# Regrouping VectorE's small work in a graph-attention kernel: Newton rounds in one block, two long sums, all first statistics in unit 0

### What is the reference?

```python
def gat_layer(x, adj, W, a_self, a_neigh, b):
    feat = jnp.einsum('nf,hfo->hno', x, W)
    attn_self = jnp.einsum('hno,ho->hn', feat, a_self)
    attn_neigh = jnp.einsum('hno,ho->hn', feat, a_neigh)
    e = attn_self[:, :, None] + attn_neigh[:, None, :]
    e = jax.nn.leaky_relu(e, LRELU_ALPHA)
    e = e + MASK_VAL * (1.0 - adj)[None, :, :]
    alpha = jax.nn.softmax(e, axis=-1)
    out = jnp.einsum('hnm,hmo->hno', alpha, feat) + b[:, None, :]
    ...
    return jax.nn.elu(out)

# two layers per graph; adj is a layer norm
x = x + gat_two_layers(ctx_512, _layernorm(x, axis=-1), ...)
x = x + experts(_layernorm(x, axis=-1), ...)
```

### Which lines change?

The Newton rounds of a group of rows follow its statistics in one block instead of one round per tile. The eight sums over 128 x 512 become two over 128 x 2048, at tiles 21 and 23 instead of one at each of tiles 16 to 23. The first statistics of all graphs stand in unit 0 (tiles 8 to 19), with one deviation for graphs 1 to 3 at tile 20, ScalarE's square root at tile 22 and its inverse at tile 24; the Newton steps for graphs 2 and 3 in unit 1 fall away. GpSimd makes graph 1's mask from tile 25 instead of 22, and graph 2's from tile 40 instead of 64.

```diff
@@ GpSimd
-                    pool.wait_ge(wa1_ready, 2 * KC)
-                    pool.wait_ge(inverse_ready, 2)
+                    pool.wait_ge(wa1_ready, 2)
...
-                for g, a in ((1, 22), (2, 2 * R), (3, 3 * R + 8)):
+                for g, a in ((1, 25), (2, R + 8), (3, 3 * R + 8)):
@@ ScalarE
-                if r == 11:
+                if r == 22:
                     act.wait_ge(var_done, 2)
-                    nc.scalar.activation(rstd[:, NC:2 * NC], rstd[:, NC:2 * NC], ACT.Sqrt).then_inc(std_done, 1)
+                    nc.scalar.activation(rstd[:, NC:TT], rstd[:, NC:TT], ACT.Sqrt).then_inc(std_done, 1)
@@ VectorE
-            def sum_product(i):
-
-                k, n = i // 2, i % 2
-                dve.wait_ge(products_ready, i + 1)
-                nc.vector.tensor_reduce(out=wa[:, 1 + k, n * H:(n + 1) * H], in_=w1_products[:, n, k, :].rearrange("p (h o) -> p h o", h=H),
+            def sum_products(n):
+
+                if n == 0:
+                    dve.wait_ge(products_ready, 2 * KC)
+                nc.vector.tensor_reduce(out=wa[:, 1:1 + KC, n * H:(n + 1) * H], in_=w1_products[:, n, :, :].rearrange("p k (h o) -> p k h o", h=H),
                                         op=ALU.add, axis=AX.X, negate=True).then_inc(wa1_ready, 1)
...
-            def newton_first(a, b):
-
+            def normal_deviation(g):
+
+                a, b = NC * g, NC * (g + 1)
                 for t in range(a, b):
                     last = nc.vector.bn_aggr(mv[:, t, :], stats[:, t, :])
                 then(last)
...
-            def newton_round(a, b):
-
-                v, y, w = newton[:, 0, a:b], rstd[:, a:b], newton[:, 1, a:b]
-                then(nc.vector.scalar_tensor_tensor(w, y, -0.5, y, ALU.mult, ALU.mult))
-                then(nc.vector.tensor_tensor(w, w, v, ALU.mult))
-                then(nc.vector.scalar_tensor_tensor(y, w, 1.5, y, ALU.add, ALU.mult))
-
-            def later_deviation(n):
-
-                a, b = 2 * NC, TT
-                if n == 0:
-                    newton_first(a, b)
-                    then(nc.vector.tensor_scalar(minus_mean[:, a:b], mv[:, a:b, 0], -1.0, None, ALU.mult))
-                else:
-                    newton_round(a, b)
-                if n == 3:
-                    dve.sem_inc(inverse_ready, 1)
+                for _ in range(3):
+                    w = newton[:, 1, a:b]
+                    then(nc.vector.scalar_tensor_tensor(w, y, -0.5, y, ALU.mult, ALU.mult))
+                    then(nc.vector.tensor_tensor(w, w, v, ALU.mult))
+                    then(nc.vector.scalar_tensor_tensor(y, w, 1.5, y, ALU.add, ALU.mult))
...
                 if n == NC:
-                    newton_first(NC * g, NC * (g + 1))
-                if NC < n <= NC + 3:
-                    newton_round(NC * g, NC * (g + 1))
+                    normal_deviation(g)
...
-                if 8 <= r < 8 + NC:
+                if 8 <= r < 8 + TT - NC:
                     last = statistics(r - 4)
-                if r == 12:
+                if r == 20:
                     then(last)
-                    deviation(NC, 2 * NC)
-                if R + 2 <= r < R + 2 + 2 * NC:
-                    last = statistics(r - R - 2 + 2 * NC)
-                    if r == R + 1 + 2 * NC:
-                        then(last)
-                if 0 <= r - R - 12 < 8 and r % 2 == 0:
-                    later_deviation((r - R - 12) // 2)
-                if 16 <= r < 16 + 2 * KC:
-                    sum_product(r - 16)
+                    deviation(NC, TT)
+                if r in (21, 23):
+                    sum_products((r - 21) // 2)
                 if r == 25:
-                    dve.wait_ge(wa1_ready, 2 * KC)
+                    dve.wait_ge(wa1_ready, 2)
...
-                if r == 20:
-                    inverse_deviation(NC, 2 * NC, 2).then_inc(inverse_ready, 1)
+                if r == 24:
+                    inverse_deviation(NC, TT, 2).then_inc(inverse_ready, 1)
```

More of the change, by code:

```diff
@@ L1192, in _ @@
                 normal_statistics(LAST, c)
-            newton_first(LAST * NC, TT)
-            for _ in range(3):
-                newton_round(LAST * NC, TT)
+            normal_deviation(LAST)
             for c in range(NC):
```

### What does the profiler show before the change?

How to read it: one execution, slowest core, us unless ns; L and a number is a source line. 1 busy time by engine, 2 the same in 40 slices (tenths; PEclk the granted TensorE clock), 3 DMA queues, 4 the chain that set the end, 5 groups by cost and what they waited for, 6 DMA issues and landing times.

```text
span 1225.0 us, 26009 instructions
## 1 busy us (share of the span) xinstructions
PE 1166.3 (95%) x7702; PEld 1072.6 (88%) x7703; DVE 807.1 (66%) x1701; ACT 576.0 (47%) x1301; POOL 652.1 (53%) x778
## 2 busy tenths in 40 slices
PE   4898999999999999999999999999999999999994
PEld 2788999898999989999998989899989999999973
DVE  6789799989998796307979364453455555545551
ACT  3565578677756677434333353222333333333431
POOL 4673577557554656344554534454554545555553
PEclk8698999999999996999999999999999999999997
DMA  7211121221221241511211274654565666656643
GB/s 234 76 42 29 36 66 51 70 79 45 77 70 39 70 182 44 215 19 18 27 18 18 47 211 74 153 142 86 142 149 132 165 152 148 152 141 150 150 70 60
DMA packets 50465, 117.87 MB, mean 96 GB/s; under 512 B 10768, under 2 KB 11792, under 8 KB 50384
## 3 DMA queue, kind: packets, MB, share of 16 engines
q0 software_dynamic: 18608, 42.74, 19.7%
q1 hardware_dynamic: 31776, 74.10, 18.2%
HBM read 84.97 MB, written 31.85 MB: 95 GB/s over the span
## 4 chain that ended last, share of the span: by engine, by line
PE 77%; DVE 10%; issue 5%; POOL 3%; ACT 2%; DVEq 1%; DMA 1%; ACTq 0%; SPq 0%; POOLq 0%
PE o_ps L1455 14%; PE o_ps L1624 8%; PE o_ps L1625 7%; PE o_ps L1626 7%; PE tr_ps L1440 7%; PE f_ps L1639 5%; PE f_ps L1641 5%; PE f_ps L1640 5%; DVE attention L1024 2%; PE f_ps L1651 2%; PE tr_ps L1611 2%; PE tr_ps L1624 2%; PE tr_ps L1625 2%; PE tr_ps L1626 2%; ACT split L851 1%
## 5 line engine op out<-in xcount | busy, mean ns | idle before, releaser
L494 POOL TENSOR_SCALAR attention<-attention,mx 128x512 f32<-128x512 f32 x256 | 189.3, 742 | 173.7 <-DVE mx L1024 171.3
L1624 PE MATMUL o_ps<-split,xT_hi 128*128 (+1 forms) x696 | 232.7, 334 | 3.1 <-DVE xT_lo L1339 3.1
L1625 PE MATMUL o_ps<-split,xT_hi 128*128 (+1 forms) x696 | 225.3, 324 | 0.0
L1626 PE MATMUL o_ps<-split,xT_lo 128*128 (+1 forms) x696 | 224.2, 322 | 0.0
L644 POOL DMA_INDIRECT out_rows<-t_sb,sidx x71 | 119.9, 1689 | 171.1 <-DVE t_sb L1353 117.2
L708 ACT ACTIVATE attention<-tr_ps 128x512 f32<-128x512 f32 x256 | 152.4, 600 | 119.2 <-PE tr_ps L1440 117.3
L1013 DVE SCALAR_TENSOR_TENSOR f_ps<-f_ps,scol,t_sb 128x512 f32<-128x512 f32 x256 | 180.8, 752 | 12.9 <-ACT f_ps L701 7.3
L1440 PE MATMUL tr_ps<-ident,attention 128*128 128x128 f32 x1024 | 166.0, 287 | 15.6 <-POOL attention L494 10.2
L1335 DVE TENSOR_TENSOR hid<-sg,o_ps 128x352 f32<-128x352 f32 x71 | 36.9, 519 | 183.5 <-ACT sg L855 181.3
L1440 PEld LDWEIGHTS tr_ps<-ident,attention 128*128 128x128 f32 x1024 | 128.4, 161 | 19.2 <-POOL attention L494 16.0
L1455 PEld LDWEIGHTS o_ps<-feat_even,attention 128*128 128x128 f32 x1024 | 133.5, 200 | 11.4 <-issue 8.9
(11 more groups left out here) (253 smaller groups left out, 2185.6 us busy)
## 6 DMA issues: line engine op xcount, KB each, us to landing
w_stage<-in_experts SPq DMA_DIRECT2D x36, 704.0 KB, 5.6
t_sb<-t_rows SPq DMA_DIRECT2D x64, 256.0 KB, 3.2
w_stage<-in_experts SPq DMA_DIRECT2D x18, 768.0 KB, 6.6
x_sb<-in_x SPq DMA_DIRECT2D x4, 1024.0 KB, 7.8
out_rows<-x_sb SPq DMA_DIRECT2D x4, 1024.0 KB, 5.7
xn_rows<-x_sb SPq DMA_DIRECT2D x4, 1024.0 KB, 4.7
out_rows<-t_sb POOLq DMA_DIRECT2D x16, 256.0 KB, 4.1
out_rows<-t_sb,sidx POOLq DMA_INDIRECT x71, 4.9
```

What stands on the lines that cost most here:

```text
L494: nc.gpsimd.tensor_scalar(ring[:, r % RING, :], ring[:, r % RING, :], -1.0, mx[:, r % RING:r % RING + 1], ALU.mult, ALU.add).then_inc(shif ...
L1624: nc.tensor.matmul(bank, xT_hi[:, i, k, :], hi, start=(k == 0), stop=False)
L1625: nc.tensor.matmul(bank, xT_hi[:, i, k, :], lo, start=False, stop=False)
L1626: last = nc.tensor.matmul(bank, xT_lo[:, i, k, :], hi, start=False, stop=(k == KC - 1))
```

### How long did it take before?

| | |
|---|---|
| time, median of 3 | 1227.85 us (1224.56 to 1229.69) |
| profiled execution: time, span | 1226.73 us, 1225.0 us |
| busy, share of the span: TensorE, VectorE | 95%, 66% |
| ScalarE, GpSimd | 47%, 53% |
| mean granted TensorE clock | 0.968 |
| share of the chain that ended last: TensorE, VectorE | 77%, 10% |

### What happened to the run time?

The kernel now needs 0.84% less time.

| | before | after |
|---|---|---|
| time, median of 8 | 1226.82 us (1220.94 to 1229.69) | 1215.57 us (1213.72 to 1217.35) |
| ratio after / before | | 0.9916, 95% interval 0.9898 to 0.9935 |
| span of the profiled execution | 1225.0 us | 1213.8 us |
| VectorE busy | 807.1 us | 798.8 us |
| mean granted TensorE clock | 0.968 | 0.980 |

A forecast was written before the change was run, and what follows sets the result against it. In units 0 and 1 it took TensorE to be fed by VectorE, and late in unit 0 by GpSimd. Terms -4.1 - 1.2 - 0.5, about -6 us, gave 1222 us, range 1214 to 1231.

The forecast's parts named there:

- six statistics, 4.1 us, lie on the path of unit 1: Start of unit 1: six statistics at 0.69 us leave VectorE's path ahead of the subtraction TensorE awaits, winning 4.1 us.
- the lower clock wins 2.3 us, of which half counts: Unit 1 behind the idle time: three tiles' short matmuls avoid the lower clock, about 2.3 us, counted as 1.2.
- the Newton steps that vanish from unit 1 give nothing: Unit 1: removing the later graphs' Newton steps gives nothing, since TensorE bounds that stretch.
- unit 0 absorbs the addition within 1 us: Unit 0: eight added statistics, 5.5 us, and a longer deviation block fit VectorE's free time, within 1 us.
- feared waits: Unit 0: late square root and masks starve TensorE, its clock falls, 10 us added, 1232 to 1235 us; slower 0.12.
- the Newton block gives nothing: Later Newton block of three rounds: nothing, since TensorE is busy 35.00 of 35.00 us with score tiles buffered ahead.
- masks out of unit 2, 0.5 us: Unit 2: moving the masks out wins 0.5 us.

### Why was the prediction right, and which of its steps missed?

Places are told by attention's 256 tiles, 32 to a unit; where an execution stands at a tile is the start of VectorE's reciprocal that ends each head's four tiles, and distances are to the kernel before. A mix is the eight short matmuls of a tile. A turned tile is one that TensorE transposes for the next unit's preparation; VectorE's subtraction of it frees the bank for the next turn. A statistic is VectorE's layer-norm sum over one block of 128 rows, and the Newton rounds refine an inverse square root from such statistics.

**Main cause.** The kernel became 0.84% faster (10.3 us) mainly because VectorE's statistics no longer stand in front of the subtraction that TensorE waits for at the start of unit 1 (eight were moved, and six of them stood ahead of it). Before, TensorE sat idle for 3.56 us there and then worked at half clock until about 109 us. With those eight statistics alone moved to unit 0, the idle time went (0.55 us is the longest wait left), the granted clock stayed at 1.00, and tiles 28 to 63 took 6.4 us less, where the whole change won 6.7 us on the same tiles; the whole kernel gained 0.34% (4.2 us; interval 0.17 to 0.50%). With them left in the same unit but behind the four subtractions, it was 0.45% faster as well. The second cause is the block of Newton rounds in the last unit, which alone gave 0.23% (2.8 us).

**The step "six statistics, 4.1 us, lie on the path of unit 1": mechanism right, size close.** The idle time fell from 3.56 to 0.39 us, which is 3.2 us. A statistic takes 0.69 us by its own row, but starts follow each other closer than that, since instructions overlap at their ends (in the changed kernel one starts at 52.24 us and the next instruction at 52.84 us), so six of them are less than six durations.

**The step "the lower clock wins 2.3 us, of which half counts": too small.** It counted three mixes at 1.60 instead of 0.84 us (2.3 us) and left out the transposes and turns: one set at 1.09 instead of 0.63 us and three at 0.85 instead of 0.44 us, 1.7 us. The full clock stayed for the whole stretch, so all 4.0 us came, and not half of a part. With the 3.2 us that makes 7.2 us, near the 6.7 us that tiles 28 to 63 won. The granted clock shows it: 0.74 between 94 and 104 us before, 1.00 after. The two levels that the rows show, a mix at 1.60 and at 0.84 us, are the 1.2 and 2.4 GHz of the Trainium skill, "TensorE: Matmul & The Clock Gate", Part 1, which says that the gate follows how busy the array has been of late. By that rule an idle time can cost more than its own length, and the trace agrees for this one (3.56 us of idle time, 4.0 us lost in slow matmuls behind it).

**The step "the Newton steps that vanish from unit 1 give nothing": it held.** With the statistics alone moved and these steps kept in unit 1, the distance stays within 0.04 us from tile 39 to tile 63.

**The step "unit 0 absorbs the addition within 1 us": right in the sum as far as one execution shows, but not by quiet absorption.** VectorE's free time there was filled: between 37 and 81 us it was busy for 42.88 us instead of 38.10, though executions differ here (40.97 us in the kernel with only the Newton rounds in a block, whose unit 0 is as before). The feared waits did come, without making the kernel slower in all. The two table loads moved with the square root and stayed one pair. VectorE waited 0.81 us for the late root and 1.33 us for the late mask. Between the two, ScalarE waited 1.32 us for VectorE, TensorE 1.70 us for ScalarE, and behind that its clock fell. After (timelines of ScalarE, VectorE and TensorE, and from the chain that ended last a mix behind the wait):

```profile
69.16 1.28 ACT L843 ACT_TABLE_LOAD   x1
...
70.70 0.23 DVE L985 RECIPROCAL rstd<-rstd 128x12 f32<-128x12 f32 x1 [0.81 <-ACT rstd L843]
...
73.90 0.60 ACT L700 ACTIVATE f_ps<-t_sb 128x512 f32<-128x512 f32 x1 [1.32 <-DVE f_ps L1012]
...
75.98 1.08 PE L1417 MATMUL tr_ps<-ident,attention 128*128 128x128 f32 x4 [1.70 <-ACT attention L707]
...
85.19 0.69 DVE L1023 CUSTOM_DVE_ANT_0 attention<-f_ps,attention 128x512 f32<-128x512 f32 x1 [1.33 <-POOL attention L540]
```

```profile
77.06 1.60 PE o_ps L1432 x8
```

And before:

```profile
50.11 1.28 ACT L844 ACT_TABLE_LOAD   x1
...
53.67 1.09 PE L1440 MATMUL tr_ps<-ident,attention 128*128 128x128 f32 x4 [2.88 <-ACT attention L708]
```

Before, the table loads near 50 us left TensorE idle for 2.88 us and at half clock after it. Without them there, the changed kernel was 6.78 us ahead at tile 15. At tile 27 only 1.55 us were left, of which 0.94 stood already at tile 7, ahead of anything that was changed. The 2.49 us for which TensorE sat idle behind the first long sum, the 1.70 us and the slow matmuls after them (granted clock 0.51 between 78.0 and 82.7 us) lie on that way back. But the kernel with only the Newton rounds in a block, its unit 0 unchanged, went from -3.95 us at tile 15 to -0.96 us at tile 27 by itself, so neither the lead nor the return is all an effect of the change. How unit 0's sum divides between the late root and the long sums stays open: statistics and late root together gave 0.42%, statistics and long sums 0.12%, statistics alone 0.34%, with intervals that overlap. That the long sums, joined to the moved statistics alone, bring a further 2.5 us is excluded.

**The step "the Newton block gives nothing": wrong in unit 7.** The forecast put it at nothing because TensorE is busy throughout and score tiles are buffered ahead. In units 3 and 5 that held: TensorE is busy for 35.00 of 35.00 us in the stretch of unit 3, and the distance between the two kernels is the same before and after. In unit 7 there are no tiles in hand: TensorE waits for VectorE, so VectorE's own time counts, and a round between tiles is longer than a round in a block. Before, VectorE's steps of one round, and GpSimd's work at that time:

```profile
456.22 0.63 DVE L1087 TENSOR_TENSOR newton<-newton 128x4 f32<-128x4 f32 x1
456.88 0.94 DVE L1088 SCALAR_TENSOR_TENSOR rstd<-newton,rstd 128x4 f32<-128x4 f32 x1
...
456.14 0.69 POOL L494 TENSOR_SCALAR attention<-attention,mx 128x512 f32<-128x512 f32 x1 [0.92 <-DVE mx L1024]
456.80 1.00 POOL L560 TENSOR_TENSOR split<-w_stage,split 128x384 fp32r<-128x384 f32 x1
```

After, a step in the block, and GpSimd:

```profile
445.29 0.16 DVE L1085 TENSOR_TENSOR newton<-newton 128x4 f32<-128x4 f32 x1
445.49 0.16 DVE L1086 SCALAR_TENSOR_TENSOR rstd<-newton,rstd 128x4 f32<-128x4 f32 x1
...
446.49 0.69 POOL L494 TENSOR_SCALAR attention<-attention,mx 128x512 f32<-128x512 f32 x1 [2.84 <-DVE mx L1023]
```

Between tiles, a step on four values per partition ends when GpSimd's instruction ends (456.85 and 456.83 us, 457.82 and 457.80 us) and takes 0.63 and 0.94 us. In the block GpSimd has no score tile to work on, it waits 2.84 us, and a step takes 0.16 us. That GpSimd is what holds the step up is read from these coinciding ends; no run changed GpSimd's work alone. The three rounds need 1.8 us in the block (443.92 to 445.69 us) and 3.6 us when spread (0.92, 1.80 and 0.92 us). The Trainium skill, "SBUF — State Buffer", Who interferes with whom, says that VectorE with two inputs in SBUF contends with GpSimd's reads for a shared pair of ports and that the second to issue waits for the whole instruction; the ends of these four instructions agree.

What follows on TensorE is the other half. It loses its clock in unit 7 in either form, and gets it back at about 458 us after and 477 us before, 19 us apart where the two kernels stood 8.6 us apart at tile 235:

```profile
464.00:470.00 6.00, 6.00 (x32) 6.00 (x30) 6.00 (x13) 4.20 (x12) 4.32 (x5) 0.50 0.01 3
470.00:476.00 6.00, 6.00 (x31) 6.00 (x31) 5.83 (x15) 3.11 (x6) 5.82 (x8) 0.50 0.47 175
```

```profile
455.40:461.40 6.00, 6.00 (x46) 6.00 (x45) 6.00 (x13) 4.32 (x11) 3.54 (x4) 0.78 0.00 0
461.40:467.40 6.00, 5.13 (x46) 4.75 (x45) 5.00 (x13) 2.96 (x7) 6.00 (x8) 1.00 0.48 178
```

(first before, then after). This part varies. From tile 235 to tile 255, six profiled kernels with spread rounds moved by 0 (the kernel before itself), -0.2, +0.4, +0.4, -3.6 and -3.6 us against the kernel before, and the two with the block by -4.8 and -3.3 us. Between tiles 235 and 247 both kernels with the block won 1.4 us, and those with spread rounds at most 0.24 us, so 1.1 to 1.4 us come from VectorE's shorter rounds. The rest is an earlier return of the clock, which spread rounds sometimes get too; whether the block makes it more frequent, two profiles can't show.

**The step "masks out of unit 2, 0.5 us".** From tile 63 to tile 71 the changed kernel won 0.3 us: close.

**The sum.** In the two profiled executions the lead at tile 255 is 11.9 us: 6.7 us from unit 1, 3.3 from unit 7, 0.3 from the start of unit 2, about 0.6 from unit 0, and 0.9 that stood at tile 7. By the medians the moved statistics alone gave 4.2 us and the Newton block alone 2.8 us; the other 3.3 of the 10.3 us are put down to no single piece by any run. The forecast had 5.3 us for unit 1, 0.5 for unit 2, nothing for the Newton block and at most 1 us of loss in unit 0. Part of its nearness in unit 1 is luck: 4.1 us for an idle time that gave back 3.2, and 1.2 us for a clock that gave back 4.0, err in opposite directions. The time, 1215.57 us, lies near the fast end of the range of 1214 to 1231 us, because the clock's term was too small and the Newton block was put at nothing.

### What carries over to other kernels?

Small work on a feeding engine is cheap or dear by what stands behind it in that engine's order: look for the instruction that the bottleneck engine waits for, and put the small work behind it or where the feeder is idle. An idle time of TensorE is to be priced with the slow matmuls and transposes that follow it, all of them, which at the start of unit 1 cost more than the idle time. Not every idle time has them: behind the 2.49 us in unit 0 of the changed kernel the granted clock was still 1.00 between 66.6 and 74.0 us, and it fell only behind a later wait of 1.70 us. Where the bottleneck engine has no tiles in hand, tiny dependent steps can be faster in one block than spread between tiles of another engine's work (three Newton rounds took 1.8 us instead of 3.6); where it has tiles in hand, their order made no lasting difference.

### What did the runs show of the hardware that was not expected?

A VectorE step on 128x4 values took 0.16 us alone and up to 0.94 us beside a GpSimd instruction, ending within 0.02 us of that instruction's end. A step with a single input shows the same: the integer shift ahead of the rounds in unit 7, 0.17 us in units 3 and 5, took 1.20 us in both kernels and ended 0.02 us after GpSimd's instruction (443.68 and 443.66 us in the changed kernel). And the lower clock in units 0 and 7 comes back at different moments in executions of the same program: two kernels whose programs equal that of the kernel before through tile 27 stood at -0.96 and +3.06 us from it there, with a granted clock between 58 and 66 us of 1.00 and 0.50, where it had 0.58. One profiled execution can't price a change of a few us in such a stretch; the medians, or a stretch in which the clock stays up, can.
